# Fixed places for each expert's first routed tile, two late weight preparations, grouped one-hots and a straight end stage in an attention and mixture-of-experts kernel

**Trace summary.** How to read it: one execution, slowest core, us unless ns; L and a number is a source line. 1 busy time by engine, 2 the same in 40 slices (tenths; PEclk the granted TensorE clock), 3 DMA queues, 4 the chain that set the end, 5 groups by cost and what they waited for, 6 DMA issues and landing times.

```text
span 1000.3 us, 22585 instructions
## 1 busy us (share of the span) xinstructions
PE 816.8 (82%) x6598; PEld 670.2 (67%) x6599; DVE 658.1 (66%) x1708; ACT 474.5 (47%) x1065; POOL 304.8 (30%) x342
## 2 busy tenths in 40 slices
PE   4579999999999876658999999999999999999100
PEld 2357777676777764437888888888888888888000
DVE  4689999999999898973444444444544455455065
ACT  2054654546464554233555555555555555555133
POOL 1010100000100000671444444444444445543224
PEclk9789999999999986698999999999999999999655
DMA  4130504143251413001222222222223232332773
GB/s 173 43 139 36 195 32 164 53 143 105 92 183 34 153 53 105 1 27 29 43 43 43 43 43 43 43 43 43 43 43 43 43 46 48 48 49 34 189 231 105
DMA packets 56254, 76.69 MB, mean 77 GB/s; under 512 B 8256, under 2 KB 51008, under 8 KB 55040
## 3 DMA queue, kind: packets, MB, share of 16 engines
q1 hardware_dynamic: 41232, 55.33, 16.4%
q0 software_dynamic: 14976, 20.78, 13.1%
HBM read 48.96 MB, written 27.26 MB: 76 GB/s over the span
## 4 chain that ended last, share of the span: by engine, by line
PE 40%; DVE 31%; issue 11%; DMA 9%; ACT 5%; POOL 3%; ACTq 0%; POOLq 0%; DVEq 0%; SPq 0%
PE ps L779 23%; PE ps L794 10%; DMA acc_d<-ysb,idxc 7%; DVE hf L1051 4%; DVE mx L1077 4%; DVE st L1031 2%; DVE hT L1061 2%; DVE wgu L1110 2%; DVE att L1040 2%; DVE small L1439 1%; DVE att L1203 1%; DVE att L1352 1%; ACT silu L594 1%; PE ps L927 1%; ACT wdn L755 1%
## 5 line engine op out<-in xcount | busy, mean ns | idle before, releaser
L779 PE MATMUL ps<-att,wgu 128*128 128x256 f16 x2574 | 321.7, 274 | 24.6 <-DVE hf L1051 22.8
L1051 DVE SCALAR_TENSOR_TENSOR hf<-ps,sc,silu 128x256 f32<-128x256 f32 x330 | 159.3, 483 | 212.0 <-ACT silu L594 154.2
L779 PEld LDWEIGHTS ps<-att,wgu 128*128 x2574 | 250.1, 98 | 63.8 <-issue 34.4
L794 PE MATMUL ps<-wdn,hT 128*128 (+1 forms) x1870 | 255.5, 274 | 6.7 <-DVE hT L1061 4.2
L594 ACT ACTIVATE silu<-ps,sc 128x256 f32<-128x256 f32 x275 | 130.2, 474 | 264.3 <-PE ps L779 259.3
L794 PEld LDWEIGHTS ps<-wdn,hT 128*128 128x128 f16 x1870 | 182.5, 99 | 34.0 <-DVE hT L1061 6.4
L779 PE MATMUL ps<-xhl,wgu 128*128 128x256 f16 x1056 | 136.8, 285 | 9.7 <-DVE hf L1051 9.6
L545 POOL DMA_INDIRECT acc_d<-ysb,idxc x78 | 124.8, 1601 | 56.9 <-POOL idxc L541 31.1
L488 POOL TENSOR_TENSOR rstd<-ve,mhalf 128x4 f32<-128x4 f32 (+1 forms) x32 | 29.8, 933 | 333.7 <-DVE ve L1036 296.7
L779 PEld LDWEIGHTS ps<-xhl,wgu 128*128 128x128 f16 x1056 | 107.0, 103 | 35.5 <-DVE hf L1051 8.7
L608 ACT CAST hT<-hf 128x256 f16<-128x256 f32 x275 | 109.9, 400 | 42.4 <-DVE hf L1051 41.1
(11 more groups left out here) (185 smaller groups left out, 879.2 us busy)
## 6 DMA issues: line engine op xcount, KB each, us to landing
wgu<-in_gu SPq DMA_DIRECT2D x8, 1408.0 KB, 8.1
att<-in_x SPq DMA_DIRECT2D x16, 512.0 KB, 3.9
wdn<-in_dn SPq DMA_DIRECT2D x8, 768.0 KB, 10.1
x_d<-att SPq DMA_DIRECT2D x8, 512.0 KB, 2.9
xn_d<-att SPq DMA_DIRECT2D x8, 512.0 KB, 3.2
acc_d<-ysb SPq DMA_DIRECT2D x16, 256.0 KB, 2.2
wgu<-x_d SPq DMA_DIRECT2D x8, 512.0 KB, 4.4
wdn<-acc_d SPq DMA_DIRECT2D x8, 512.0 KB, 6.0
```

What stands on the lines that cost most here:

```text
L779: ins = te.matmul(o, slot_gu(slot, hw, k, j), x(hx, k), start=(n == 0), stop=(n == len(TERMS) - 1))
L794: ins = te.matmul(y_bank(u, tt), h(hh), slot_dn(slot, c, hw), start=(c == 0 and n == 0 and tt == 0), stop=(c == FC - 1 and n == 1 and tt = ...
L1051: v.scalar_tensor_tensor(out=hf[lo:P, c % 2 * TW:(c % 2 + 1) * TW], in0=up, scalar=scale_of(slot, 1, lo, P), in1=silu[lo:P, c % 2 * TW:(c ...
```

**Starting point.**

| what | value |
|---|---|
| median of 3 runs | 1003.06 us (1001.59 to 1010.2) |
| the profiled execution, its own time | 1002.26 us |
| its span | 1000.3 us |
| TensorE (PE) matmul busy | 816.8 us, 82% |
| VectorE (DVE) busy | 658.1 us, 66% |
| ScalarE (ACT) busy | 474.5 us, 47% |
| GpSimd (POOL) busy | 304.8 us, 30% |
| chain that ended last, by engine | PE 40%, DVE 31%, issue 11%, DMA 9%, ACT 5%, POOL 3% |
| mean granted TensorE clock | 0.928 |

**Computes.**

```python
x = x + layernorm(linear_attention(layernorm(x)))   # 32 heads of 8, no softmax, group norm
xf = layernorm(x).reshape(4096, 256)
shared = ffn(xf, shared_gate, shared_up, shared_down)          # 256 -> 704 -> 256
probs = softmax(xf @ gate_w.T)                                 # 8 experts
topw, topi = top_k(probs, 2);  topw = topw / (topw.sum(-1, keepdims=True) + 1e-20)
comb = zeros((4096, 8)).at[arange(4096)[:, None], topi].add(topw)
routed = sum(ffn(xf, gw[e], uw[e], dw[e]) * comb[:, e:e+1] for e in range(8))
out = x + layernorm(shared + routed)
# ffn(x, g, u, d) = (silu(x @ g.T) * (x @ u.T)) @ d.T
```

**Change tried.**

- The first routed tile of each of the 8 experts stands at a fixed place (tile i belongs to expert i+1's slot for i below 8), and these eight tiles are written out straight with constant slots; the other 31 tiles follow in the order of the experts, the first of them by itself and the rest in the loop as before. Each expert has at least one tile, also where it has no token.
- The weights of the last two of the nine slots are no longer prepared beside the last batch and in TAIL but in the steps of the first routed tiles (LATE, lay_out). The lists ORDER, LAST_ORDER and TAIL are arranged anew.
- One-hots: four pairs of columns of the upper part of the position are made by one instruction of VectorE with broadcast operands; the lower part for three of four column pairs is made by VectorE and for one by GpSimd (before: one and three); the buffers are four deep.
- Scatter: both indirect DMAs of a tile are issued, then the gather of a later tile, then the wait for both. Before, the gather stood between the two, and the second was issued when the first had landed. Rows of empty places go to 256 spare rows where they went to 128.
- The end: batches are laid out with four whole rows for each partition; six batches of x are loaded during the routed tiles, before the last of them; the steps of VectorE, ScalarE and GpSimd are written out in one order (END); the inverse root is taken by GpSimd; six of the eight final additions stay on GpSimd and two go to VectorE.

```diff
...
+NPRE = 7
+NEAR = 6
...
+END = [("c_stats", 0), ("c_shift", 0), ("c_stats", 1), ("c_add", 0), ("c_stats", 2), ("c_shift", 1), ("c_add", 1), ("c_stats", 3),
+         ("c_add", 2), ("c_shift", 2), ("c_shift", 3), ("c_stats", 4), ("c_add", 3), ("c_stats", 5), ("c_shift", 4), ("c_stats", 6),
+         ("c_shift", 5), ("c_add", 4), ("c_add", 5), ("c_shift", 6), ("c_stats", 7), ("v_add", 6), ("c_shift", 7), ("v_add", 7)]
+
+
+LATE = {divmod(17 * (s - NPRE) + at, FC): (kind, s, part)
+        for s in range(NPRE, NSLOT)
+        for at, kind, part in ((0, "max", 0), (2, "max", 1), (4, "max", 2), (6, "diag", 0), (7, "spread", 0), (8, "scale", 0),
+                               (9, "prep", 0), (11, "prep", 1), (13, "prep", 2), (15, "prep", 3))}
...
+        OHB, POOL_H = 4, 1
+        OHG = NTB // OHB
+        OHR = 4
+        oh_lo = [(wdn[:, (E - 1) * SLOT_DN + n * 1024:(E - 1) * SLOT_DN + (n + 1) * 1024] if n < OHR - 1 else attw[:, 2048:2560].bitcast(F16)).rearrange(
+            "p (m h c) -> p m h c", m=2, h=OHB) for n in range(OHR)]
+        oh_hi = [wgu[:, (E - 1) * SLOT_GU + n * 2 * OHB * NCOL:(E - 1) * SLOT_GU + (n + 1) * 2 * OHB * NCOL].rearrange(
+            "p (m h c) -> p m h c", m=2, h=OHB) for n in range(OHG)]
+        hif16 = state[:, 0:NTB].bitcast(F16)
+        col16 = state[:, NTB:NTB + NTILE].bitcast(F16)
+        tile_of = attw[:, 552:552 + NTILE]
         posf, lof, hif = (attw[:, 2560 + 2 * NTB * n:2560 + 2 * NTB * (n + 1)] for n in range(3))
-        cmb_dev = [small[:, NT * r:NT * (r + 1)] for r in range(4)]
         cmb_shift = [small[:, 16 + NT * r:16 + NT * (r + 1)] for r in range(4)]
         idx_s = ones[:, 0:NCOL].bitcast(I32)
         xg = attw[:, 0:2 * TT * (D + E)].rearrange("p (r t d) -> p r t d", r=2, t=TT)
-        xt16 = att[:, 0:1024].bitcast(F16).rearrange("p (r h k s) -> p r h k s", r=2, h=2, k=KD)
-
-        GB = 4
-        NGRP = B // GB
-        y_rows = wdn[:, 0:B * 2048].bitcast(F32).rearrange("p (n t d) -> p n t d", n=B, t=NT)
-        x2_rows = wgu[:, 0:B * 2048].bitcast(F32).rearrange("p (n t d) -> p n t d", n=B, t=NT)
-
-        def rows_of(arr, g, r):
-            return arr[:, bass.ds(GB * g + r, 1)].rearrange("p n t d -> p (n t) d")
+        xt16 = xhl[:, :].rearrange("p (r h k s) -> p r h k s", r=2, h=2, k=KD)
+
+        y_rows = wdn[:, SLOT_DN:SLOT_DN + B * 2048].bitcast(F32).rearrange("p (n t d) -> p n t d", n=B, t=NT)
+        x2_near = [att[:, 1024 * n:1024 * (n + 1)] for n in range(5)] + [attw[:, 1056:2080]]
+        x2_far = [wgu[:, SLOT_GU + 2048 * n:SLOT_GU + 2048 * (n + 1)].bitcast(F32) for n in range(B - NEAR)]
+        x2_rows = [rows.rearrange("p (t d) -> p t d", t=NT) for rows in x2_near + x2_far]
...
+                if b >= NPRE and kind.startswith("prep"):
+                    continue
...
-            sp.wait_ge(gu_done, FC * (2 * B + NTILE))
-            load_rows(x2_rows, x2_d, x2_loaded, 2)
-
+            for s in range(NPRE + 1, E):
+                stage_slot(s)
+
+            def batch_rows(src, n):
+                return src[n * S:(n + 1) * S, :].rearrange("(p t) d -> p t d", t=NT)
+
+            sp.wait_ge(prep_lo, NSLOT * NG)
+            for n in range(B):
+                if n == NEAR:
+                    sp.wait_ge(gu_done, FC * (2 * B + NTILE))
+                sp.dma_start(x2_rows[n], batch_rows(x2_d, n)).then_inc(x2_loaded[n], 16)
             sp.wait_ge(dn_done, FC * (2 * B + NTILE + 1))
             sp.wait_ge(scattered, 16 * TT * NTILE)
-            load_rows(y_rows, acc_d, acc_loaded, GB)
-            with sp.Fori(0, B) as n:
-                sp.wait_ge(out_made, n + 1)
-                sp.dma_start(of[bass.ds(n * S, S), :].rearrange("(t p) d -> p t d", p=P), rows_of(x2_rows, 0, n)).then_inc(out_stored, 16)
+            for n in range(B):
+                sp.dma_start(y_rows[:, n], batch_rows(acc_d, n)).then_inc(acc_loaded[n], 16)
+            for n in range(B):
+                sp.wait_ge(out_made[n], 1)
+                sp.dma_start(batch_rows(of, n), x2_rows[n]).then_inc(out_stored, 16)
             sp.wait_ge(out_stored, 16 * B)
...
-                    for h in range(1, OHB):
+                    if step[1] == 0:
+                        pool.wait_ge(prep_lo, NPRE * NG)
+                    wait(pool, onehot_used, step[1] - OHR + 1)
+                    for h in range(OHB - POOL_H, OHB):
                         j = OHB * step[1] + h
-                        wait(pool, onehot_used, j - OHB + 1)
                         for m in range(2):
                             n = m * NTB + j
-                            ins = g.tensor_scalar(oh_lo[:, h, m, :], iota16[:, :], lof[:, n:n + 1], None, ALU.is_equal)
+                            ins = g.tensor_scalar(oh_lo[step[1] % OHR][:, m, h, :], iota16[:, :], lof[:, n:n + 1], tokf[:, j:j + 1], ALU.is_equal, ALU.mult)
                         ins.then_inc(onehot_lo_made, 1)
 
 
@@ -544,10 +564,10 @@
                 for t in range(TT):
                     g.indirect_dma_start(acc_d, bass.IndirectOffsetOnAxis(ap=idxc[:, 4 + t:5 + t], axis=0), ysb[:, t * D:(t + 1) * D], None,
                                          compute_op=ALU.add).then_inc(scattered, 16)
-                    if t == 0 and ahead:
-                        gather_x(i + 3, r, False)
-                    pool.wait_ge(scattered, 16 * (TT * i + t + 1))
-                    passed(pool)
+                if ahead:
+                    gather_x(i + 3, r, False)
+                pool.wait_ge(scattered, 16 * TT * (i + 1))
+                passed(pool)
                 pool.sem_inc(y_added, 1)
 
...
 
 
-            with pool.Fori(0, NGRP) as k:
-                for r in range(GB):
-                    pool.wait_ge(x2_loaded[r], 16 * (k + 1))
-                    pool.wait_ge(cmb_norm, NT * (GB * k + r + 1))
-                    passed(pool)
-                    g.tensor_tensor(rows_of(x2_rows, k, r), rows_of(x2_rows, k, r), rows_of(y_rows, k, r), ALU.add).then_inc(out_made, 1)
+            for step in END:
+                kind, n = step
+                if kind == "c_stats":
+                    pool.wait_ge(cmb_ve, n + 1)
+                    if n >= 4:
+                        pool.wait_ge(cmb_norm, n - 3)
+                    g.tensor_tensor(rstd[n % 4][:, :], ve[n % 4][:, :], mhalf[:, :], ALU.pow).then_inc(cmb_rstd, 1)
+                if kind == "c_add":
+                    pool.wait_ge(x2_loaded[n], 16)
+                    pool.wait_ge(cmb_norm, n + 1)
+                    g.tensor_tensor(x2_rows[n], x2_rows[n], y_rows[:, n], ALU.add).then_inc(out_made[n], 1)
 
...
+            for i in range(E):
+                routed(i, i % 2, i + 1, i if i else None)
+            s1 = act.value_load(eid[0:1, E:E + 1], min_val=1, max_val=E)
+            routed(E, 0, s1, True)
+            with act.Fori(E + 1, NTILE - 2, 2) as i:
...
-            pe.wait_ge(prep_lo, NSLOT * NG)
             turn_x(0, 0, True)
-            slot0 = expert_of(0)
             slot_before, slot_next = pe.alloc_register("slot_before"), pe.alloc_register("slot_next")
-            nxt = routed(0, 0, slot0, None, later=lambda: expert_of(1))
-            pe.reg_mov(slot_before, slot0)
-            pe.reg_mov(slot_next, nxt)
-            with pe.Fori(1, NTILE - 2, 2) as i:
+            for i in range(E - 1):
+                routed(i, i % 2, i + 1, i if i else None)
+            nxt = routed(E - 1, 1, E, E - 1, later=lambda: expert_of(E))
+            after = routed(E, 0, nxt, E, later=lambda: expert_of(E + 1))
+            pe.reg_mov(slot_before, nxt)
+            pe.reg_mov(slot_next, after)
+            with pe.Fori(E + 1, NTILE - 2, 2) as i:
                 s0 = pe.snap(slot_before, min_val=1, max_val=E)
                 s1 = pe.snap(slot_next, min_val=1, max_val=E)
                 s2 = routed(i, 1, s1, s0, later=lambda: expert_of(i + 1))
...
-                if kind == "prep_max":
-                    prep_max(B, step[1], last_gu, last_dn)
-                if kind == "prep_diag":
-                    prep_diag(B)
-                if kind == "prep_scale":
-                    prep_scale(B, tail_base)
-                if kind == "prep":
-                    prep(B, step[1], last_gu, last_dn)
...
                 if kind == "one_hots":
 
-                    for h in range(OHB):
-                        j = OHB * step[1] + h
-                        wait(dve, onehot_used, j - OHB + 1)
+                    if step[1] == 0:
+                        dve.wait_ge(prep_lo, NPRE * NG)
+                    wait(dve, onehot_used, step[1] - OHR + 1)
+                    at = OHB * step[1]
+                    for h in range(OHB - POOL_H):
                         for m in range(2):
-                            n = m * NTB + j
-                            if h == 0:
-                                v.tensor_scalar(oh_lo[:, h, m, :], iota16[:, :], lof[:, n:n + 1], None, ALU.is_equal)
```

(164 more changed lines are left out.)

102 lines of the change are left out of this document (43 added, 59 removed), and 24 rows, old and new, of tables (LAST_ORDER, ORDER, TAIL).

**Effect.** The kernel now needs 5.2% less time.

The kernel after takes 952.26 us (median of 10 runs, 945.78 to 959.78), the kernel before 1003.3 us (median of 10, 1001.59 to 1010.2). The ratio is 0.9483, with a 95% interval from 0.9445 to 0.9521. The runs of the kernel before fall into two groups, here 1001.59 to 1005.38 us (seven) and 1009.08 to 1010.2 us (three), and in the experiments more of them fell into the longer group, so that the ratios given there can be up to half a per cent low and small differences rest on the stages of the traced runs. The profiled execution of after took 953.89 us, with a span of 952.1 us.

What follows compares the result with a forecast made beforehand. VectorE was taken to bound before the tiles, TensorE in them, then serial scatters and a little-overlapped end stage. 1003 - 23 + 5 - 11 - 12 - 10 = 952 us; forecast 950 us, range 926 to 970.

Steps and rivals of the forecast that it cites:

- this stall: In the routed tiles, TensorE's waits of nearly 1 us in most tiles: 10 of 29.3 us counted as saved, unsure.
- The stretch before the tiles: Before the routed tiles, bound by VectorE: 27 us of its work leaves, 23 us counted as time saved.
- the two weight preparations: They leave the stretch before the tiles; one is some 11 us of VectorE.
- the grouped one-hots: Before the routed tiles: about 5 us of VectorE saved.
- The late preparations: Weight preparations return inside the first six routed tiles, where VectorE is about half idle: +5 us.
- The backlog: Last scatters after the matrix products: two in flight and less load traffic leave about 10 of 21 us, -11 us.
- the end stage: After the last scatter, 50 us: the straight order takes one batch's steps off the next one's path, -12 us.
- The slower case: Late preparations delay the first six tiles (+30 us), no gain before the tiles or at the end: 1015 us.

**Why the prediction was right.**

The forecast was 950 us and the kernel takes 952.26 us. The range held it, but that the sum came so near is partly luck: errors cancelled.

**The main cause is the order of the scatters.** In the kernel before with this order alone (both scatters of a tile, then the gather, then one wait, and the spare rows that this needs), the time fell from 1011.2 to 968.52 us, to a ratio of 0.959, where the whole change reaches 0.9483. The traced span fell by 33.4 us. Of these, 22.4 us lie between the first and the last routed tile, where TensorE had waited 22.8 us in 26 waits of up to 1 us for VectorE's hidden values and now waits for them no more; 7.9 us are the backlog of scatters after the last matrix product. The pieces of the change do not add up: taken out of the kernel after, the order costs less, as the ratio goes from 0.9483 to 0.9641. So the rest of the change by itself reaches 0.9641, and which of the two is worth more these runs do not tell (intervals 0.9528 to 0.9651 and 0.9587 to 0.9696). The step of the prediction that was mis-sized most is this stall: it counted 10 of 29.3 us of waits, since it was not sure that the second scatter was to blame. Of the 29.3 us it read as the tiles' stall, 6.5 us in 4 waits lie before the tiles and stayed. The timeline of the kernel before shows one such tile (start, duration, engine, line, and in brackets the idle time before):

```profile
516.66 0.47 ACT L594 ACTIVATE silu<-ps,sc 128x256 f32<-128x256 f32 x1 [1.14 <-PE ps L779]
...
516.95 1.47 PE L779 MATMUL ps<-att,wgu 128*128 128x256 f16 x12
...
518.82 1.62 POOL L545 DMA_INDIRECT acc_d<-ysb,idxc  x1 [0.31 <-issue]
...
520.61 0.47 ACT L594 ACTIVATE silu<-ps,sc 128x256 f32<-128x256 f32 x1 [2.64 <-PE ps L779]
...
521.75 1.48 PE L779 MATMUL ps<-att,wgu 128*128 128x256 f16 x12 [0.93 <-DVE hf L1051]
```

The product that the second silu (a step of the hidden values, on ScalarE) waits for ends at 518.42 us by its record (516.95 + 1.47), but its semaphore, the signal that it is done, rises at 520.50 by the trace's semaphore events. That is 2.08 us later, just after the second scatter's instruction on GpSimd has ended (518.82 + 1.62 = 520.44). ScalarE then starts late, VectorE's hidden value is late, and TensorE waits 0.93 us. In 25 tiles of the kernel before this signal is 2.02 to 2.12 us late and rises within 0.1 us of the end of the second scatter's instruction. From tile 29 on it is 1.1 to 1.3 us late, and there TensorE does not wait for VectorE. In the kernel after a gather is last on GpSimd, and the delay is shorter:

```profile
564.41 0.47 ACT L619 ACTIVATE silu<-ps,sc 128x256 f32<-128x256 f32 x1 [0.57 <-PE ps L806]
...
564.77 1.47 PE L806 MATMUL ps<-xhl,wgu 128*128 128x256 f16 x12
...
565.51 1.08 POOL L554 DMA_INDIRECT attw<-xn_d,idxc  x1 [0.30 <-issue]
...
566.94 0.47 ACT L619 ACTIVATE silu<-ps,sc 128x256 f32<-128x256 f32 x1 [1.77 <-PE ps L806]
```

Here the semaphore comes 0.58 us late (566.24 to 566.83), and TensorE does not wait. Put back alone into the kernel after, the old order gave eight runs of 963.8 to 980.8 us. In a traced run of 966.66 us the signal is at most 1.33 us late, and most tiles have no stall; in one of 980.8 us it is 2.10 to 2.19 us late in 19 tiles, which stand 12.5 us apart. So the old order lets the stall arise, but not in every run, and the stall goes with a delay of about 2.1 us. Why TensorE's report, or the product itself, is late at that place, and not during the other instructions of this kind on GpSimd, stays open. The page "Perfetto Trace Analysis" of the Trainium skill, section "Tensor Engine Instruction (MATMUL, LD_WEIGHTS)", says that a product's end in the profile is estimated and that the semaphore is sent once PSUM has acknowledged the writes. This trace agrees that the two can differ (2.08 us here); it does not tell what held the signal.

**The stretch before the tiles was sized right where it was looked at.** The prediction took 23 us for the two weight preparations and the grouped one-hots that leave it. From the last batch's output product to tile 0 the kernel after is 22.6 us shorter. Two stretches, from that product to the counting product of the routing and from there to some 5.5 us before tile 0, show it in the kernel before (columns: length, then busy time of TensorE's products, weight loads, VectorE, ScalarE, GpSimd, granted clock, DMA share, GB/s), with VectorE busy 40.77 of 43.8 and 50.52 of 53.6 us:

```profile
348.40:392.20 43.80, 32.05 (x211) 25.27 (x211) 40.77 (x115) 24.20 (x44) 2.09 (x2) 0.83 0.23 83
...
392.20:445.80 53.60, 33.59 (x245) 23.84 (x245) 50.52 (x169) 16.10 (x32) 32.92 (x48) 0.75 0.06 12
```

and in the kernel after the same work is

```profile
354.70:388.60 33.90, 23.82 (x193) 20.11 (x193) 29.32 (x96) 19.14 (x38) 2.01 (x2) 0.98 0.30 102
...
388.60:429.70 41.10, 30.53 (x256) 23.58 (x256) 37.88 (x134) 11.86 (x29) 15.85 (x17) 0.85 0.09 22
```

VectorE's work fell by 11.5 and 12.6 us, the stretches by 9.9 and 12.5. With one preparation put back beside the last batch, its stretch grew from 33.9 to 47.0 us and the ratio from 0.9483 to 0.9563: that VectorE's work is the time there is shown. The prediction took 5 us of VectorE for the grouped one-hots; they gave 3.0 us (21.2 us before, 18.2 after), since VectorE also took over part of them from GpSimd. Nearly all the rest of the 24.1 us (11.5 + 12.6) is the two preparations, 12.1 us for the one that was put back.

**What it left out: the new list of the middle batches.** The list is the order in which every engine takes the steps of these batches, and the prediction spoke of no cost there. With the old list put back alone the ratio fell to 0.9395 and the last batch's output product came 6.1 us earlier. With the new list the granted clock of TensorE fell from 1.0 to 0.5 (1.2 GHz) for 3 to 7 us in five places between 81 us and that product, 24 us together. In other traced runs with the new list it stood at 0.5 for 10 to 34 us there, and the product came at 347.9 to 358.8 us, so the cost follows the falls of the clock and varies from run to run.

**The late preparations cost more than the 5 us that were counted.** In the kernel before with the new scatter order, tile 9 comes 102.4 us after tile 0; in the kernel after it takes 110.6, 8.2 us more. The prediction looked at VectorE's idle time. A wait that it did not look at stands in the trace of the kernel after, in the timeline of ScalarE:

```profile
459.07 1.47 ACT L667 ACTIVATE wgu<-wgu,pw 128x1408 f16<-128x1408 f32 x1 [0.42 <-DVE sc L1139]
460.45 0.82 ACT L649 ACTIVATE ysb<-ps,yw 128x256 f32<-128x256 f32 x2
```

and in the chain of waits after it:

```profile
469.10 3.52 DMA attw<-xn_d,idxc
472.66 0.66 PE ps L953 x4
```

A piece of preparation (1.47 us) stands right before the first tile's result on ScalarE; its scatters wait for that result, and the gather of tile 3 stands behind the scatters and lands just as TensorE needs it. Tile 3 comes 14.4 us after tile 2, and tiles 4 to 9 follow 11.4 to 13.3 us apart, where the run with the new scatter order alone has 11.4 to 11.7. Yet with only one preparation left among the tiles they took 110.4 us, with a fall of the clock among them, so a cost in proportion to the work is not shown; how it divides between ScalarE's pieces and the rest of the new code stays open.

**The backlog was sized right, the end a little too large.** The prediction gave 11 us for the scatters after the last product, and it was 9.8 (21.0 to 11.2). It gave 12 us for the end stage, and it was 8.3 (50.3 to 42.0). The interleaved list is what brings it: batch by batch the same end stage takes 54.8 us. What is left is partly GpSimd's additions: VectorE's operation on 128x4 values takes some 0.17 us each time in the batch-by-batch run, and 2.30 us in two of its eight places in the kernel after, where it starts 0.06 us after an addition and ends with it. The page "SBUF — State Buffer" of the Trainium skill, section "SBUF: two separate sides", says that an operation of VectorE with two inputs in SBUF and one of GpSimd that reads SBUF use one shared pair of ports, and that the one that comes second waits for the whole instruction of the other. This trace agrees (2.30 us beside an addition of 2.34 us).

In sum: the stall brought 12 us more than counted (22.4 for 10), and the batch list (6), the first tiles (3) and the end (4) took about as much away. The slower case that the prediction named, with late preparations at +30 us and no gain before the tiles and at the end, adds up to 1012 us by its own terms (1003 + 30 - 11 - 10) and not to 1015.

**What to carry to other kernels.**

Where two indirect transfers and a gather share one queue engine, issue all that has no data between it before the first wait; here the two scatters of a tile hit different rows, as the empty places of each got rows of their own. That one reordering took the time to a ratio of 0.959 by itself, while all the rest of the change without it reached 0.9641. Moving work off the engine that bounds a stretch gives back nearly its busy time, but look at what stands right behind it where it goes: here a 1.47 us piece stood in front of a tile's result, and a gather three tiles on came late behind it. Time a rearranged instruction list by itself, with the granted clock beside it: here it cost 6.1 us in the traced runs and made the runs spread over 14 us.

**What the runs showed of the hardware.**

- The semaphore of a finished TensorE product rose 2.02 to 2.12 us after the product's recorded end in one place of 25 of the 39 routed tiles of the kernel before, within 0.1 us of the end of an indirect DMA instruction on GpSimd, while most others came 0.01 us after their end. A wait "for TensorE" can last long past the end that the profile gives its product.
- The kernel after with the old scatter order showed the 2.1 us delay in 19 tiles of a traced run of 980.8 us and nowhere in one of 966.66 us; six of its runs on one chip took 964.5 to 977.9 us.
- With the new batch list the granted clock fell to 0.5 at 114 us, after a wait of 1.34 us for VectorE before the product at 111.51 us; with the old list the longest wait at that place is 0.71 us and the clock stayed at 1.0. The runs of the kernel after spread from 945.78 to 959.78 us (mean granted clock 0.951 to 0.931), those with the old list from 948.28 to 949.11 us. Whether that one wait is what lets the clock fall was not tried.
- Five traced runs with the new batch list had the clock at 0.5 for 10 to 34 us between 81 us and the last batch's output product, and the product came the later the longer that was (347.9 to 358.8 us).
